# Initial loads inside the latent attention's own program, feed-forward weights behind the second chunk's stacks, key rows cleared first

## The diff under test

The block of `load` goes away. Its parts become methods of a class `Inputs`, called at the head of SyncE's and GpSimd's lists inside the block of `attend`. Among the loads, the masks move behind the key weights and the second chunk of tokens. The two feed-forward loads are issued by SyncE after the stacks of chunk 1. The clearing (memset) of two rows of `k_stack` and of a part of `future_q` moves from `constants`, behind the first normalization's statistics, into `make` at the head of GpSimd's list. TensorE waits at its head until the identity matrices are made.

```diff
-            load(nc, kept, raw, stacks, probs, x_in, ...)
-            attend(nc, kept, LATENT, raw, None, stacks, probs, out_a)
+            inputs = Inputs(nc, held, kept, raw, stacks, probs, x_in, ...)
+            attend(nc, kept, LATENT, raw, inputs, None, stacks, probs, out_a)
...
-def load(nc, kept, raw, stacks, probs, x_in, ...):
...
-        with nc.Block() as block:
-            @block.sync
-            def _(sp):
...
+class Inputs:
...
+    def load(self, sp):
...
+        load_x(0)
+        sp.dma_start(raw.k_up[:], wk_upT).then_inc(raw.q_loaded, 16)
+        sp.dma_start(probs[:, 2].rearrange("p a (b d) -> p (a b) d", d=D),
+                     wqT_a.rearrange("(h p) d -> p h d", p=P)).then_inc(raw.q_loaded, 16)
+        sp.dma_start(raw.kv_down[:], wkv_down.rearrange("(c p) n -> p c n", p=P)).then_inc(raw.kv_loaded, 16)
+        load_x(1)
+        sp.dma_start(raw.masks[:, 0:P], future_q).then_inc(raw.masks_loaded, 16)
+        sp.dma_start(raw.masks[:, P:2 * P], future_k).then_inc(raw.masks_loaded, 16)
+        sp.dma_start(raw.masks[:, 2 * P:], future_own).then_inc(raw.masks_loaded, 16)
+        sp.dma_start(raw.v_up[:], wv_upT).then_inc(raw.o_loaded, 16)
+        sp.dma_start(probs[:, 3].rearrange("p a (b d) -> p (a b) d", d=D),
+                     wo_a.rearrange("(h p) d -> p h d", p=P)).then_inc(raw.o_loaded, 16)
+        for c in range(2, CHUNKS):
+            load_x(c)
+
+    def load_feed_forward(self, sp):
+        w_gu, w_down, raw = self.sources[6], self.sources[7], self.raw
+        sp.dma_start(raw.gu[:].rearrange("p (t d) -> p t d", d=D), w_gu.rearrange("(t p) d -> p t d", p=P)).then_inc(raw.ffn_loaded, 16)
+        sp.dma_start(raw.down[:].rearrange("p (t d) -> p t d", d=HID), w_down.rearrange("(t p) d -> p t d", p=P)).then_inc(raw.ffn_loaded, 16)
+
+    def make(self, pool):
...
+        pool.wait_ge(self.constants, 5)
+        nc.gpsimd.memset(LATENT.words(self.stacks.k[MROW:ROWS]), -1.0).then_inc(self.raw.primed, 1)
+        pool.wait_ge(self.raw.primed, 1)
+        nc.gpsimd.memset(kept["future_q"][:, 0:CH - P], 0.0).then_inc(self.raw.masks_ready, 1)
+        pool.wait_ge(self.raw.masks_ready, 1)
...
+                inputs.load(sp)
                 for op in order:
                     if op[0] == "parts":
                         stack(op[1])
+                        if op[1] == 1:
+                            inputs.load_feed_forward(sp)
...
-                if rotary:
-
-                    pe.wait_ge(weights.zeroed, 4)
+                pe.wait_ge(inputs.constants, 5)
...
                 def constants():
 
-                    nc.gpsimd.memset(att.words(stacks.k[MROW:ROWS]), -1.0).then_inc(raw.primed, 1)
-                    pool.wait_ge(raw.primed, 1)
                     pool.wait_ge(raw.masks_loaded, 48)
-                    nc.gpsimd.memset(kept["future_q"][:, 0:CH - P], 0.0).then_inc(raw.masks_ready, 1)
...
+                inputs.make(pool)
                 for op in order:
                     if op == ("norm", 1) and not rotary:
                         constants()
```

More of the change, by code:

```diff
@@ L582, in build_kernel @@
             raw = Raw(nc, held, probs)
-            load(nc, kept, raw, stacks, probs, x_in, wqT_a, wkv_down, wk_upT, wv_upT, wo_a, w_gu, w_down, future_q, future_k, future_own)
-            attend(nc, kept, LATENT, raw, None, stacks, probs, out_a)
+            inputs = Inputs(nc, held, kept, raw, stacks, probs, x_in, wqT_a, wkv_down, wk_upT, wv_upT, wo_a, w_gu, w_down, future_q, future_k, future_own)
+            attend(nc, kept, LATENT, raw, inputs, None, stacks, probs, out_a)
         out_b = sb("rotary_out", [P, len(ROTARY.units), CH])
@@ new lines, with __init__, load_x @@
+class Inputs:
+    def __init__(self, nc, held, kept, raw, stacks, probs, *sources):
+        self.nc, self.kept, self.raw, self.stacks, self.probs, self.sources = nc, kept, raw, stacks, probs, sources
+        self.blank, self.constants = (held.enter_context(nc.semaphore(f"w_{n}")) for n in ("blank", "constants"))
+    def load(self, sp):
+        x_in, wqT_a, wkv_down, wk_upT, wv_upT, wo_a, w_gu, w_down, future_q, future_k, future_own = self.sources
+        x, raw, probs = self.kept["x"], self.raw, self.probs
+        def load_x(c):
+            tiles = slice(c * CHUNK_TILES, (c + 1) * CHUNK_TILES)
+            sp.dma_start(x[:, tiles], x_in.rearrange("(t p) d -> p t d", p=P)[:, tiles]).then_inc(raw.x_loaded[c], 16)
+        load_x(0)
[17 more added lines that the diff above has]
+    def make(self, pool):
+        nc, kept, ident, ident16 = self.nc, self.kept, self.kept["ident"], self.kept["ident16"]
+        nc.gpsimd.memset(ident[:], 0.0).then_inc(self.blank, 1)
+        nc.gpsimd.memset(ident16[:], 0.0).then_inc(self.blank, 1)
+        nc.gpsimd.memset(kept["ones"][:], 1.0).then_inc(self.constants, 1)
+        nc.gpsimd.memset(kept["half"][:], -0.5).then_inc(self.constants, 1)
+        pool.wait_ge(self.blank, 2)
+        pool.wait_ge(self.constants, 2)
+        nc.gpsimd.memset(kept["w_down"][64:P, HB - 1, :], 0.0).then_inc(self.constants, 1)
+        pool.wait_ge(self.constants, 3)
+        for m in (ident, ident16):
+            nc.gpsimd.affine_select(out=m[:], in_=m[:], compare_op=ALU.not_equal, fill=1.0, base=0,
+                                    pattern=[[-1, P]], channel_multiplier=1).then_inc(self.constants, 1)
+        pool.wait_ge(self.constants, 5)
[3 more added lines that the diff above has]
+        pool.wait_ge(self.raw.masks_ready, 1)
@@ L746, in quantize, with attend @@
     return nc.vector.tensor_tensor(work, work, bits, ALU.add)
-def attend(nc, kept, att, raw, weights, stacks, probs, o_t):
+def attend(nc, kept, att, raw, inputs, weights, stacks, probs, o_t):
     rotary = att is ROTARY
```

## What the kernel has to compute

```python
x = L0_attn_a_x                                   # (2, 2048, 256)
x = x + attn_a(layernorm(x), wq, wk_down, wv_down, wk_up, wv_up, wo)
x = x + ffn(layernorm(x), w_gate, w_up, w_down)
x = x + attn_b(layernorm(x), Wq, bq, Wk, bk, Wv, bv, Wo, bo)
x = x + ffn(layernorm(x), w_gate, w_up, w_down)

def attn_a(x, ...):
    q = x @ wq                                    # 8 heads of 128
    k = (x @ wk_down) @ wk_up                     # 2 groups, 32 latent columns each
    v = (x @ wv_down) @ wv_up
    ...
    return softmax(causal(q k^T * 128 ** -0.5)) v @ wo

def ffn(x, w_gate, w_up, w_down):
    h = silu(fp4(x) @ fp4(w_gate).T) * (fp4(x) @ fp4(w_up).T)
    return fp4(h) @ fp4(w_down).T
```

## Where the time went without the edit

| | before |
|---|---|
| median of 3 runs | 825.74 us (825.32 to 830.01) |
| profiled execution: time, span of the slowest core | 827.55 us, 825.5 us |
| spans of the cores | 811.8 us (core 2, clock 0.935) to 825.5 us (core 6, clock 0.911) |
| TensorE matmul busy | 732.0 us, 89% |
| VectorE busy | 606.2 us, 73% |
| ScalarE busy | 349.7 us, 42% |
| GpSimd busy | 226.0 us, 27% |

### Profiler output for the unedited kernel

How to read it: one execution, slowest core, us unless ns; L and a number is a source line. 1 busy time by engine, 2 the same in 40 slices (tenths; PEclk the granted TensorE clock), 3 DMA queues, 4 the chain that set the end, 5 groups by cost and what they waited for, 6 DMA issues and landing times. The chain is left out here.

```text
span 825.5 us, 12025 instructions; the slowest of 8 cores (811.8 to 825.5 us)
## 1 busy us (share of the span) xinstructions
PE 732.0 (89%) x3890; PEld 396.7 (48%) x3890; DVE 606.2 (73%) x1468; ACT 349.7 (42%) x721; POOL 226.0 (27%) x181
## 2 busy tenths in 40 slices
PE   0988999999999999969988899899888999999864
PEld 0644445545454543323566777678542233344543
DVE  0684677887888789977499999998549989824532
ACT  0112224445446456636333353445443046787611
POOL 0330014556636447300122234323310000002010
PEclk9988868999999999989999999999958589999976
DMA  8370004004000000000030000000100000000000
GB/s 248 106 173 2 2 0 111 16 15 97 15 2 15 1 14 2 1 14 1 2 74 4 0 1 1 1 1 1 27 1 15 0 2 1 3 15 20 11 17 6
DMA packets 22295, 21.41 MB, mean 26 GB/s; under 512 B 8634, under 2 KB 16828, under 8 KB 22204
## 3 DMA queue, kind: packets, MB, share of 16 engines
q1 hardware_dynamic: 21468, 19.07, 9.0%
q0 software_dynamic: 768, 1.57, 0.8%
HBM read 11.29 MB, written 0.62 MB: 14 GB/s over the span
## 5 line engine op out<-in xcount | busy, mean ns | idle before, releaser
L1146 ACT ACTIVATE latent_probs<-latent_ps_scores 128x512 f32<-128x512 f32 (+3 forms) x320 | 152.8, 539 | 174.8 <-PE latent_ps_scores L1057 69.2
L1202 POOL TENSOR_TENSOR latent_probs<-latent_probs 128x2048 f32<-128x2048 f32 (+2 forms) x30 | 111.1, 3703 | 145.8 <-ACT latent_probs L1146 145.7
L1342 DVE TENSOR_REDUCE latent_piece_max<-latent_ps_slot 128x1 f32<-128x512 f32 x192 | 120.9, 682 | 20.8 <-PE latent_ps_slot L1009 20.3
L1009 PE MATMUL latent_ps_slot<-latent_k_stack,latent_q_stack 96*128 96x512 f32 (+3 forms) x320 | 120.3, 434 | 2.3 <-DVE latent_piece_max L1347 1.0
L1053 PE MATMUL latent_ps_scores<-latent_q_stack,latent_k_stack 98*128 98x512 f32 (+3 forms) x320 | 118.2, 419 | 4.4 <-DMA latent_q_stack<-latent_max_part 3.2
L1794 ACT ACTIVATE rotary_probs<-rotary_ps_scores 128x512 f32<-128x512 f32 (+3 forms) x160 | 72.3, 550 | 67.6 <-PE rotary_ps_scores L1686 54.2
L1009 PEld LDWEIGHTS latent_ps_slot<-latent_k_stack,latent_q_stack 96*128 96x128 f32 x320 | 58.9, 202 | 73.9 <-issue 70.9
L1053 PEld LDWEIGHTS latent_ps_scores<-latent_q_stack,latent_k_stack 98*128 98x128 f32 x320 | 62.5, 200 | 46.3 <-ACT latent_probs L1146 33.6
L1347 DVE CUSTOM_DVE_ANT_0 latent_ps_slot<-latent_ps_slot,future_q 128x128 f32<-128x128 f32 (+3 forms) x128 | 60.1, 515 | 26.5 <-PE latent_ps_slot L1009 26.5
L1072 PE MATMUL latent_ps_out<-latent_probs,latent_v_tiles 128*32 128x512 f32 (+3 forms) x640 | 76.5, 551 | 0.2
L1664 PE MATMUL rotary_ps_slot<-rotary_k_stack,rotary_q_stack 96*128 96x512 bf16 x160 | 65.9, 453 | 7.1 <-DVE rotary_piece_max L2027 3.5
(11 more groups left out here) (187 smaller groups left out, 1098.0 us busy)
## 6 DMA issues: line engine op xcount, KB each, us to landing
latent_q_stack<-latent_q_part SPq DMA_DIRECT2D x48, 128.0 KB, 3.4
x_tok<-in_x SPq DMA_DIRECT2D x4, 512.0 KB, 8.0
latent_inverse<-latent_inverse SPq DMA_DIRECT2D x28, 64.0 KB, 2.0
latent_k_stack<-latent_k_part POOLq DMA_DIRECT2D x24, 64.0 KB, 3.3
raw_gu<-in_w_gu SPq DMA_DIRECT2D x1, 1408.0 KB, 12.8
latent_probs<-in_wqT_a SPq DMA_DIRECT2D x1, 1024.0 KB, 9.6
latent_probs<-in_wo_a SPq DMA_DIRECT2D x1, 1024.0 KB, 9.0
rotary_inverse<-rotary_inverse SPq DMA_DIRECT2D x16, 64.0 KB, 2.0
```

The lines of the kernel that those rows point to most:

```text
L1009: last = nc.tensor.matmul(out[:, 0:w], stacks.q[0:MROW, u % att.ring, row * P:(row + 1) * P], stacks.k[0:MROW, g % att.kv_groups, c * CH:c ...
L1146: nc.scalar.activation(att.heads_of(probs[:, s % att.probs_slots, bank], off), att.heads_of(ps_s[number % SCORE_BANKS][:], off), ACT.Exp, ...
L1202: nc.gpsimd.tensor_tensor(both, both, more, ALU.add).then_inc(pair_added, 1)
L1342: nc.vector.reduce_max(piece_max[:, u, row, c:c + 1], scored, AX_X).then_inc(slot_read, 1)
```

## On the chip

New time over old: 0.9841, so faster.

| | before | after |
|---|---|---|
| median | 827.11 us (825.32 to 830.01, 4 runs) | 813.81 us (811.41 to 815.14, 4 runs) |
| ratio, 95% interval | 1 | 0.9841 (0.9805 to 0.9878) |
| profiled execution: time, span of the slowest core | 827.55 us, 825.5 us | 815.14 us, 813.3 us |
| mean over the cores, profiled execution: first matmul | 20.34 us | 12.16 us |
| ... first transposition | 28.41 us | 18.98 us |

The kernel is 1.6% faster, 13.3 us by the medians.

What follows compares the result with a forecast made beforehand. The prediction took the kernel, where the change acts, to be bound by its opening: first transposition at about 18.5 instead of 27.8 us, so 825.7 - 9.3 gives 816.4 us, between 811.5 and 820.5.

Steps and rivals of the forecast that it cites:

- The sum: Whole kernel: first transposition 9.3 us earlier, all of it reaching the end, for 816.4 us.
- The wait for the end of the program of loads: Opening: no engine passes the loads' program before SyncE's last issue, started at 14.45 us and taking 4.85; first matmul at 19.75.
- the carry to the end: After the first transposition: instruction order is fixed and waits for no clock time, so the whole 9.3 us reaches the end.
- The landing of the query weights: Opening: issued at 1.77 us, landing 9.6 us later at 11.4; absorption can then start and, at 7.00 us, end at 18.4.
- The clearing: Beside the first normalization (4.82 us, releasing the first transposition at 27.82): clearing while nothing runs takes that stretch off the path.
- The feed-forward weights: Behind chunk 2's stacks, issued by 57.3 us: 2,112 KB in at most 19.8 us; through, or a microsecond or two of delay.
- The way to 831 us: Strongest opposing way: weights hold first scores back 7 us and slowest core draws a worse TensorE clock, 8 us more.

## Afterwards

### Why the prediction was right, and where it was off

**The main cause, shown.** The kernel before kept its loads in a program of their own, and no engine entered the attention until SyncE had issued the last of them at 19.3 us. TensorE's first matmul started 0.45 us after that, at 19.75 us on the slowest core (20.34 us in the mean of the cores), though its weights had landed at 11.4. In one program it starts when they land, at 12.16 us in the mean, 8.2 us earlier. The first transposition moves from 28.41 to 18.98 us, 9.4 us: the other 1.2 us come from the first normalization, which ended about 1 us after this first group of matmuls before and now ends far ahead of it. Taking only the feed-forward loads out of the program of the loads moved its end to 14.09 us, the first matmul to 14.51 us on the slowest core, and shortened the mean span by 6.0 us.

**The sum.** The forecast was 9.3 us less, 816.4 us; 813.81 us was measured, and 816.41 us when the same kernel was measured again. The wait for the end of the program of loads and the carry to the end hold: spans averaged over all cores and runs fell by 10.4 and 10.6 us, and the time from the first transposition to the end stayed near 790 us (790.2 before, 789.9 after, 787.9 in the second profile of the changed kernel). That the first median moved by 13.3 us is not explained by any stage. The other 3 us are the distance of the slowest core from the mean of the cores: 3.9 us in the first set of the changed kernel, 7.0 us in the second, 6.9 us in the kernel before. As the same kernel shows both, it is read as a draw; what sets it stays open. About 1 us of the mean beyond the opening's 9.4 lies within the scatter of these runs and is left open too.

**The landing of the query weights: too early for this profile, and luck in the difference.** The forecast took the duration of before on one core, 9.6 us, put the landing at 11.4 and the first transposition at 18.5. In the first profile of the changed kernel the weights took 10.7 us on the slowest core and landed at 12.5; in the mean of the cores the first matmul started at 12.16 and the first transposition at 18.98, 0.5 us late. In the second profile of the same kernel they came at 11.40 and 18.22, and in the kernel before the same transfer took 8.9 to 10.7 us on the eight cores of one execution: the landing moves by as much from core to core and from one execution to the next. That the 0.5 us did not show in the difference of 9.3 us was luck: the core that the forecast was read from had left the old program early, 0.6 us ahead of the mean.

**The clearing: the step that was wrong.** The forecast said that the clearing of the key rows stretches the first normalization to 4.82 us, and that clearing first takes that stretch off the path. In the kernel before, the stretch was on the path by little over a microsecond only, since the absorption (TensorE's first group of matmuls, which folds the key up-projection into the query weights) ended about 1 us before the normalization: with the program of the loads kept and the clearing alone put first, the normalization fell from 4.82 to 1.73 us, but the first transposition came only 1.4 us earlier, the mean span was 1.7 us shorter, and the time of the slowest core did not clearly change (ratio 0.998, 0.9952 to 1.0008). In one program it is not on the path at all: with the clearing put back behind the statistics the normalization took 4.64 us again and the first transposition stayed at 18.69 us. The step did no harm to the 9.3 us because they were taken as the difference of two starts, not as a sum of parts. The Trainium skill, "SBUF — State Buffer", section "SBUF: two separate sides", says that a GpSimd instruction and a VectorE instruction in a two-port mode take a shared port pair as an exclusive lock, so that one blocks for the whole of the other's instruction. The trace agrees for the clearing, though it does not show the mode: of the normalization's four instructions one took 3681 ns beside the clearing's 3.51 us, where each takes some 407 ns undisturbed.

**The feed-forward weights: no delay.** The forecast left room for a microsecond or two. On the slowest core they landed at 60.3 us, 1.1 us before the first row maxima were issued, and TensorE waited for those 3.14 us, as before (3.19). The way to 831 us, weights that hold the first scores back 7 us, did not come about; the margin was thin, under 0.1 us on core 3. With the loads at the head of the one program the mean span was 808.0 us, the same as the changed kernel's 807.6 and 807.8 within the scatter: their new place is worth nothing by itself. With the program of the loads left in place, that move alone was worth 6 us.

### What to carry to other kernels

Here a program of loads ended when its last transfer had been issued (the next program's first matmul followed 0.40 to 0.45 us later on every core), not when its first consumer could start, and the last issue alone took 4.85 us: read the start of the first matmul, what released it, and when its operand landed, and compare the three. The gain of merging was the difference of one start, that of the first work behind everything that the merging moved (here the first transposition, 9.4 us; the first matmul alone moved by 8.2). With the order of the work behind it fixed, it reached the end whole. Parts of one change are not to be added: here issuing the feed-forward loads late gave 6 us alone, and nothing once the programs were one.

### What the runs showed of the hardware

- In the kernel before, SyncE took 0.43 us to issue the 1,024 KB of query weights at 1.77 us, with two loads ahead of them, and 4.85 us to issue the 704 KB of down weights at 14.45 us, behind thirteen loads. The down weights took 0.79 us to issue in the changed kernel, at 49.32 us behind the stacks.
- The next program did not wait for the landing of the last load: its first matmul started at 19.75 us, while the down weights landed at 29.6 (14.45 + 15.1).
- The changed kernel, with the same work on each core, took between 801.2 and 812.6 us on the cores of one execution, with mean granted clocks of 0.936 to 0.916. Over 19 runs of the kernel before, the mean over cores scattered by 1.3 us (standard deviation), while the slowest core lay 7 us above it. For a change of about 1%, spans averaged over cores tell more than the median of the slowest.
